# Expert weights, modulation and wide products of an adaLN block with attention and a mixture of experts, brought another way

### What is the reference?

```python
# x: (4, 512, 128) f32; c: (4, 128); wmod: (128, 768); E = 8 experts, H = 512, TOP_K = 2
mod = (silu(c) @ wmod).reshape(4, 6, 1, 128)
sa, ca, ga, sb, cb, gb = (mod[:, i] for i in range(6))
ga, gb = (2 * (g >= 0) - 1) * maximum(abs(g), 0.25)     # each of the two
h = layernorm(x) * (1 + ca) + sa
# q, k, v = h @ W.T + b; softmax within segments of 32 tokens, plus
# attention among the 16 first tokens of the segments, added to every token of each
x = x + ga * (attention(h) @ Wo.T + bo)
h = layernorm(x) * (1 + cb) + sb
g = softmax(h @ gate_w + gate_b); top_g, top_i = top_k(g, 2)
# for each token and each of its two experts e:
#   y = relu(h @ w1[e] + b1[e]) @ w2[e] + b2[e]
x = x + gb * (top_g[0] * y[0] + top_g[1] * y[1])
```

### Which lines change?

There are three parts. First, w1 no longer lies in SBUF: for each tile SyncE reads the expert's number into a register and copies its 128x512 weights (256 KB) from DRAM to one of four buffers, from the fourth tile on after the hidden product of four tiles back; this copy stands in SyncE's queue ahead of the tile's rows. ScalarE no longer copies weights. Second, the modulation rows of batches 1 to 3 go to DRAM and are read back spread over 128 partitions, instead of three products and three copies by ScalarE; batch 0 stays as it was. Third, products whose moving side is 256 or 512 columns wide are issued in pieces of 128 columns.

```diff
...
     RING = 16
+    AHEAD = 4
     WARM = 11
...
         xtT = ring("xtT", 2, [P, P])
-        w1_now = ring("w1_now", 2, [P, H])
+        w1_now = ring("w1_now", AHEAD, [P, H])
         relu = ring("relu", 2, [P, HC, P])
...
         y = ring("y", RING, [P, P])
-        y01 = [w1_sb[:, 2 * b:2 * b + 2].rearrange("p e h -> p (e h)").rearrange("p (t k d) -> p t k d", t=TPB, k=TOP_K)
+        y01 = [picks_sb[:, 2 * b:2 * b + 2].rearrange("p e h -> p (e h)").rearrange("p (t k d) -> p t k d", t=TPB, k=TOP_K)
                for b in range(B)]
         out_rows = [x_all[:, b] for b in range(B)]
+        mod_dram = nc.dram_tensor("mod_dram", (B, 4, P), F32, kind="Internal").ap()
         rows_dram = nc.dram_tensor("rows_dram", (EMPTY + P, ROW), F32, kind="Internal").ap()
...
             sp.dma_start(gate_b_sb[:], gate_b.partition_broadcast(P)).then_inc(small_in, 16)
-            sp.dma_start(w1_sb[:], w1.rearrange("e p h -> p e h")).then_inc(expert_in, 16)
+            sp.wait_ge(S["rows_ok"], 1)
+            sp.dma_start(mod_dram, mod_rows).then_inc(mod_out, 16)
+            sp.wait_ge(mod_out, 16)
+            for b in range(1, B):
+                sp.dma_start(modB[:, b], mod_dram[b:b + 1].broadcast_to([P, 4, P])).then_inc(modB_in[b - 1], 16)
             sp.dma_start(w2_sb[:], w2.rearrange("e (k p) d -> p e k d", p=P)).then_inc(expert_in, 16)
...
+            experts = [sp.alloc_register(f"sp_expert{i}") for i in range(4)]
             def load(j):
+                load_experts(sp, experts, j, 4)
+                e = sp.snap(experts[j % 4], min_val=0, max_val=E - 1)
+                if j >= AHEAD:
+                    sp.wait_ge(S["h_psum"], j - AHEAD + 1)
+                sp.dma_start(w1_now[j % AHEAD][:], w1[bass.ds(e, 1)].squeeze(0)).then_inc(w1_in[j % AHEAD], 16)
                 lo, hi = PLANS[PLAN_OF[j]]
...
-                pool.wait_ge(S["modB_ok"], b + 1)
+                if b:
+                    pool.wait_ge(modB_in[b - 1], 16)
                 if b == 0:
+                    pool.wait_ge(S["modB_ok"], 1)
                     pool.wait_ge(S["wvo_ok"], 1)
...
-            experts = [act.alloc_register(f"act_expert{i}") for i in range(4)]
-            def bring_w1(j):
-                load_experts(act, experts, j, 2)
-                e = act.snap(experts[j % 4], min_val=0, max_val=E - 1)
-                if j >= 2:
-                    act.wait_ge(S["h_psum"], j - 1)
-                nc.scalar.activation(w1_now[j % 2][:], w1_sb[:, bass.ds(e, 1), :].squeeze(1), ACT.Copy).then_inc(S["w1_ok"], 1)
             def features(j):
...
                     features(j + 2)
-                    bring_w1(j + 2)
                 if j:
...
                 if i == B + 1:
-                    act.wait_ge(expert_in, 32)
-                    bring_w1(0)
-                    bring_w1(1)
                     features(0)
...
+            def product(out, weights, moving, first=True, last=True):
+                width = moving.shape[-1]
+                for c in range(0, width, P):
+                    mm = nc.tensor.matmul(out[:, c:c + P], weights, moving[:, c:c + P], start=first and c == 0, stop=last and c + P == width)
+                return mm
             def token_rows(b):
...
                     pe.wait_ge(S["qT_ok"], b)
-                nc.tensor.matmul(BQ[0][:], WqT[:], hT[b % 3][:], start=True, stop=True).then_inc(S["q_psum"], 1)
+                product(BQ[0], WqT[:], hT[b % 3]).then_inc(S["q_psum"], 1)
                 if b:
                     pe.wait_ge(S["kT_ok"], b)
-                nc.tensor.matmul(BQ[1][:], WkT[:], hT[b % 3][:], start=True, stop=True).then_inc(S["k_psum"], 1)
+                product(BQ[1], WkT[:], hT[b % 3]).then_inc(S["k_psum"], 1)
...
-                nc.tensor.matmul(bank[:], select[:, b], mod_rows.rearrange("b g d -> b (g d)"), start=True, stop=True).then_inc(S["bcast_psum"], 1)
+                product(bank, select[:, b], mod_rows.rearrange("b g d -> b (g d)")).then_inc(S["bcast_psum"], 1)
...
                     load_experts(pe, experts, j, 2)
-                    pe.wait_ge(S["w1_ok"], j + 1)
+                    w1_j = w1_now[j % AHEAD]
+                    pe.wait_ge(w1_in[j % AHEAD], 16 * (j // AHEAD + 1))
                     pe.wait_ge(S["xtT_ok"], j + 1)
                     for k in range(HC):
-                        mm = nc.tensor.matmul(FG[u][:, k * P:(k + 1) * P], w1_now[u][:, k * P:(k + 1) * P], xtT[u][:],
+                        mm = nc.tensor.matmul(FG[u][:, k * P:(k + 1) * P], w1_j[:, k * P:(k + 1) * P], xtT[u][:],
                                               start=True, stop=True)
...
                     pe.wait_ge(S["y_ok"], TILES - 1 + (c - 6))
-                nc.tensor.matmul(SUM[c][:, 0:2 * P], denseT[:, b], b2_blocks[:, half].rearrange("g t d -> g (t d)"),
-                                 start=True, stop=False)
+                product(SUM[c], denseT[:, b], b2_blocks[:, half].rearrange("g t d -> g (t d)"), last=False)
                 pe.wait_ge(S["base_ok"], b + 1)
-                nc.tensor.matmul(SUM[c][:, 0:2 * P], ident[:], x2[:, b, half].rearrange("p t d -> p (t d)"), start=False, stop=False)
+                product(SUM[c], ident[:], x2[:, b, half].rearrange("p t d -> p (t d)"), first=False, last=False)
...
                 b, half = parts[c]
-                out_cols = SUM[c][:, 0:2 * P].rearrange("p (t d) -> p t d", t=2)
                 pe.wait_ge(y_in[c], 16)
...
                     pe.wait_ge(S["picks_added"], ADDED.index(c) + 1)
-                    mm = nc.tensor.matmul(out_cols, ident[:], xn[b][:, half], start=False, stop=True)
+                    mm = product(SUM[c], ident[:], xn[b][:, half].rearrange("p t d -> p (t d)"), first=False)
                 else:
-                    for k in range(TOP_K):
-                        mm = nc.tensor.matmul(out_cols, ident[:], y01[b][:, half, k], start=False, stop=k == TOP_K - 1)
+                    for t in range(TPB // 2):
+                        for k in range(TOP_K):
+                            mm = nc.tensor.matmul(SUM[c][:, t * P:(t + 1) * P], ident[:], y01[b][:, half.start + t, k], start=False,
+                                                  stop=t == TPB // 2 - 1 and k == TOP_K - 1)
                 mm.then_inc(S["sum_psum"], 1)
...
             pe.wait_ge(S["wT_ok"], 1)
-            nc.tensor.matmul(BV[0:B, :], siluT[:], wmod_sb[:, 2 * P:6 * P], start=True, stop=True).then_inc(S["mod2_psum"], 1)
+            product(BV[0:B], siluT[:], wmod_sb[:, 2 * P:6 * P]).then_inc(S["mod2_psum"], 1)
             nc.tensor.matmul(BT[1][:, 0:P], Wnat["v"], WoT[:], start=True, stop=True)
...
                     attention(i - 1)
-                if i == 0:
-                    pe.wait_ge(S["wvo_ok"], 1)
-                    spread_modulation(1, BT[1])
                 if i == B + 1:
...
                     bring(1)
-                    pe.wait_ge(expert_in, 32)
+                    pe.wait_ge(expert_in, 16)
                     step(0)
...
                     attention(i - 1)
-                if i == 1:
-                    pe.wait_ge(S["modB_ok"], 2)
-                    spread_modulation(2, BT[1])
                 if i + 1 < B:
...
+                if b:
+                    dve.wait_ge(modB_in[b - 1], 16)
                 dve.wait_ge(S["xc_ok"], b + 1)
...
```

More of the change, by code:

```diff
@@ L103, in adaln_block @@
         gate_b_sb = sb("gate_b_sb", [P, E])
-        w1_sb, w2_sb = sb("w1_sb", [P, E, H]), sb("w2_sb", [P, E, HC, P])
+        w2_sb, picks_sb = sb("w2_sb", [P, E, HC, P]), sb("picks_sb", [P, E, H])
         b1_rows = sb("b1_rows", [E * HC, P])
@@ L194, in adaln_block @@
             "plan_ok pad_ok gT_psum gT_ok inv_ok base_ok "
-            "xtT_psum xtT_ok w1_ok h_psum relu_ok out_psum y_ok picks_added sum_psum o_ok").split()
+            "xtT_psum xtT_ok h_psum relu_ok out_psum y_ok picks_added sum_psum o_ok").split()
         S = {n: sem(n) for n in names}
@@ L199, in adaln_block @@
         w_in, col_in, small_in, wmod_in, pads_in = (sem(n) for n in ("w_in", "col_in", "small_in", "wmod_in", "pads_in"))
-        expert_in = sem("expert_in")
+        expert_in, mod_out = sem("expert_in"), sem("mod_out")
+        modB_in = [sem(f"modB_in{b}") for b in range(1, B)]
         b1_in, b2_in = sem("b1_in"), sem("b2_in")
         rows_out = [sem(f"rows_out{b}") for b in range(B)]
+        w1_in = [sem(f"w1_in{i}") for i in range(AHEAD)]
         xt_in = [sem(f"xt_in{i}") for i in range(RING)]
@@ L512, in _ @@
                                          scale=SCALE, accum_out=ssum[u][0:NSEG, TPB:TPB + 1]).then_inc(S["expg_ok"], 1)
-                if i < 2:
-                    spread_modulation(i + 1, BT[1])
                 if i + 1 < B:
@@ L521, in _ @@
                     attention_features(0)
-                    spread_modulation(3, BV)
                 if gated:
@@ L591, in own_values @@
                     pe.wait_ge(S["fold_ok"], 1)
-                elif b == 1:
-                    pe.wait_ge(S["modB_ok"], B)
```

(2 more changed lines are left out.)

### What does the profiler show before the change?

One profiled execution on the slowest core, in us unless ns is written; L12 is line 12 of the kernel. 1 busy time (PEld: TensorE's weight loads), 2 busy tenths in 40 slices (PEclk: granted clock), 3 DMA queues, 4 the chain that ended last, 5 costly groups with the idle time before them and its releaser, 6 DMA issues.

```text
span 172.7 us, 4028 instructions
## 1 busy us (share of the span) xinstructions
PE 152.7 (88%) x1084; PEld 125.6 (73%) x1084; DVE 116.8 (68%) x546; ACT 82.6 (48%) x215; POOL 87.7 (51%) x119
## 2 busy tenths in 40 slices
PE   7679999998886765599799996999999999999993
PEld 2323567584875664399699995999999999964572
DVE  6567679597689988578976789865566556620062
ACT  2113674979875424546355563656566555510000
POOL 6230264420877878767777762455445545550000
PEclk9957999999999555569999999999999999999999
DMA  5999910000111011722653433221221001002984
GB/s 129 252 298 354 290 52 4 19 2 0 38 46 62 31 48 47 171 79 50 164 146 94 124 94 79 61 67 50 74 62 33 29 19 43 18 23 79 269 254 126
DMA packets 19830, 16.76 MB, mean 97 GB/s; under 512 B 3727, under 2 KB 16598, under 8 KB 19810
## 3 DMA queue, kind: packets, MB, share of 16 engines
q1 hardware_dynamic: 16434, 11.89, 25.0%
q0 software_dynamic: 2272, 4.24, 7.3%
q10 hardware_dynamic: 1104, 0.40, 0.9%
HBM read 10.64 MB, written 6.33 MB: 98 GB/s over the span
## 4 chain that ended last, share of the span: by engine, by line
PE 66%; POOL 10%; issue 7%; DVE 6%; DMA 5%; SPq 2%; ACT 1%; DVEq 0%; POOLq 0%
PE BQ L682 18%; PE BM L696 10%; PE BV L696 9%; POOL rows_dram L367 9%; DMA xc<-in_L_attn_Wo 3%; PE BQ L559 2%; PE BT L673 2%; DVE relu L1054 2%; PE BS L764 2%; PE BQ L562 1%; DMA rows_dram<-rows,slot 1%; PE BS L641 1%; DMA xt<-rows_dram 1%; PE BV L608 1%; PE BT L552 1%
## 5 line engine op out<-in xcount | busy, mean ns | idle before, releaser
L1054 DVE TENSOR_SCALAR relu<-BQ,b_cols 128x128 f32<-128x128 f32 x156 | 43.9, 343 | 24.1 <-PE BQ L682 23.3
L389 POOL DMA_INDIRECT y_dram<-y,xt x39 | 38.4, 984 | 29.8 <-ACT y L459 19.7
L682 PE MATMUL BQ<-xtT,w_now 128*128 128x128 f32 x312 | 43.2, 284 | 1.1 <-ACT xtT L453 0.7
L682 PEld LDWEIGHTS BQ<-xtT,w_now 128*128 128x128 f32 x312 | 39.6, 199 | 1.7 <-issue 1.6
L367 POOL DMA_INDIRECT rows_dram<-rows,slot x32 | 31.9, 998 | 16.6 <-issue 8.8
L449 ACT ACTIVATE w_now<-w_sb 128x512 f32 x39 | 24.4, 628 | 8.8 <-issue 8.4
L696 PE MATMUL BM<-w_sb,relu 128*128 x152 | 20.3, 276 | 2.5 <-DVE relu L1054 2.5
L696 PE MATMUL BV<-w_sb,relu 128*128 x160 | 21.3, 276 | 0.1
L453 ACT ACTIVATE xtT<-BT 128x128 f32<-128x128 f32 x39 | 10.8, 277 | 22.1 <-PE BT L673 21.8
L696 PEld LDWEIGHTS BM<-w_sb,relu 128*128 128x128 f32 x152 | 18.5, 192 | 3.0 <-issue 3.0
L696 PEld LDWEIGHTS BV<-w_sb,relu 128*128 128x128 f32 x160 | 19.4, 192 | 0.5 <-issue 0.5
(11 more groups left out here) (229 smaller groups left out, 245.9 us busy)
## 6 DMA issues: line engine op xcount, KB each, us to landing
xt<-rows_dram SPq DMA_DIRECT2D x39, 65.0 KB, 2.1
w_sb<-in_L_ffn_w SPq DMA_DIRECT2D x1, 2048.0 KB, 9.9
w_sb<-y_dram SPq DMA_DIRECT2D x8, 256.0 KB, 5.4
x_all<-in_L_attn_x SPq DMA_DIRECT2D x4, 256.0 KB, 5.2
out_x<-x_all SPq DMA_DIRECT2D x8, 128.0 KB, 1.8
y_dram<-y,xt POOLq DMA_INDIRECT x39, 2.3
rows_dram<-pad_rows SPq DMA_DIRECT2D x9, 65.0 KB
rows_dram<-rows,slot POOLq DMA_INDIRECT x32, 2.4
```

The costliest lines, as they stand in the source:

```text
L389: nc.gpsimd.indirect_dma_start(y_dram, bass.IndirectOffsetOnAxis(xt[i][:, DEST:DEST + 1].bitcast(U32), 0), y[i][:], None, bounds_check=N * ...
L682: mm = nc.tensor.matmul(FG[u][:, k * P:(k + 1) * P], w1_now[u][:, k * P:(k + 1) * P], xtT[u][:], start=True, stop=True)
L1054: ins = nc.vector.tensor_scalar(relu[u][:, k], FG[u][:, k * P:(k + 1) * P], b1_e[:, k:k + 1], 0.0, ALU.add, ALU.max)
```

### How long did it take before?

| What | Value |
|---|---|
| Median of 3 runs | 175.13 us (174.13 to 180.07) |
| The profiled execution's own time | 175.46 us |
| Its span in the profile | 172.7 us |
| PE, PE weight load busy | 152.7, 125.6 us |
| DVE, ScalarE, POOL busy | 116.8, 82.6, 87.7 us |
| Mean granted clock of TensorE | 0.92 |

### What was expected?

PE was taken to set the tile loop's pace at 1.90 us a tile. From 175.1 us: -3.4 before the loop, +2.3 at its start, +2.5 in it, -2.0 at the end, giving 174.5 us, range 170 to 181.

### Faster or slower?

New time over old: 1.078, so slower.

The changed kernel takes 188.06 us (187.64 to 189.46, 4 runs), the kernel before 176.84 us on the same chip (174.13 to 180.07, 4 runs). The ratio is 1.078, 95% interval 1.068 to 1.089: slower. The profiled execution took 187.64 us, its span is 185.8 us, against 172.7 us before. Some executions of every version have a lower granted clock near their end and take some per cent longer, so every ratio leaves them out (1.078 is not the quotient of the two medians), and of a profile that shows it only the lines before the sum are read.

A forecast was written before the change was run, and what follows sets the result against it.

The forecast's parts named there:

- the order of SyncE's queue in the tile loop: Tile loop: rows queue behind gated weight copies, arriving just in time; with the pad stores, +2.5 us together.
- a usual tile: Tile loop: two issues of 0.5, 2.1 to land and 0.5 behind 256 KB make 3.6 us, against 3.8.
- The pad stores: Tile loop: eight stores plus register loads take about 4.5 us, some 3 inside the stall at DVE's reciprocal.
- The rival: Tile loop: weights keep DMA queues busy, rows take 4.4 us, total 181 us; slower by over 2% had chance 0.26.
- Modulation by DMA: Before the loop: three spread products of 1.05 us each leave the chain, -3.0 us.
- Pieces: Products cut into 128 columns: perhaps -0.4 us at the query products, -2.7 at the sum, -2.0 kept there.
- Start of the loop: Loop start: a register load (0.74 us) and two weight copies issue before the second tile's rows, +2.3 us.
- ScalarE's copies: Tile loop: ScalarE's weight copy (0.63 us) is hidden behind PE, so its removal alone brings nothing.

### Why was the prediction wrong?

The kernel was predicted at 174.5 us, within 170 to 181, and took 188.06 us against 176.84, slower by a ratio of 1.078.

**The main cause, and the step that failed.** The prediction gave the order of SyncE's queue in the tile loop 2.5 us: rows would come "just in time, with a little loss". It measured 11.8 us (93.3 us from the first hidden product to the sum, 81.5 before). The mechanism was named, but its size was wrong. A tile's rows had been fetched up to 16 tiles ahead: for tiles 16 to 38 the issue stood 11.6 to 21.4 us ahead of the transposition that uses them. Now they stand in SyncE's queue behind a weight copy that waits for the hidden product of four tiles back, and PE needs them two tiles (3.8 us) after that: the issue stands 1.7 to 4.6 us ahead. SyncE waited at a weight copy 25 times, 23.9 us in all. With eight buffers instead of four, and the same traffic, the kernel took 176.5 us beside 175.4 of the kernel before, and the loop 81.5 us. With the weight copies issued from ScalarE's queue it took 177.2 us, and the loop 81.6. Both keep the weights in DRAM, so the cause is the coupling of the rows to the weight buffers, not the copies.

**Where the 2.5 us went wrong.** The sum set 3.6 us for a usual tile (two issues, landing, and half a microsecond for standing behind 256 KB) against the 3.8 us at hand. That half held: the rows land in 2.6 us in the median instead of 2.1. But the usual tile had no register load in it. SyncE loads eight row addresses between weights and rows every eighth tile, and from tile 9 on this took 1.7 to 1.8 us. The prediction had gone by the first such load of the kernel before, 0.74 us, and by half a microsecond at the pad stores; the later loads of eight in that same trace took 1.7 to 1.9 us. The Trainium skill, "Runtime: NRT & Kernel Launch", section "Instruction fetch mechanics", puts a `TENSOR_LOAD` at about 200 ns a register. The trace agrees roughly, though these loads read SBUF: 0.21 to 0.25 us a register in most loads of four and eight, less in the first ones (0.52 us for eight).

The pad stores were priced at 4.5 us with their register loads, 3 of them inside a stall that DVE's reciprocal makes anyway. That stall was 2.0 us. From the load of the pad addresses at 102.07 us to the issue of tile 17's rows at 112.45 SyncE took 10.4 us, since the wait until the pad stores had landed, the expert numbers (0.87 us) and the row addresses (1.67 us) come on top. The transpositions of tiles 16 and 17 came 4.1 and 2.1 us late, 4.2 us net of the old stall. The granted clock was 1.00 before the wait and 0.50 after it, so that the next group of products took 2.07 us instead of 1.06. Of the 21 tiles behind them 15 lost 0.1 to 1.2 us each, 6.0 us together, and 1.6 us were lost ahead of tile 15.

**The rival.** The way to the other side was said to be that weights keep the DMA queues busy, at 181 us. That was the smaller part. In a kernel that copies 2 KB of weights instead of 256 KB at the same place in the queue the loop still took 90.3 us, so 8.8 of 11.8 us are there without the traffic. The other 3.0 us go with rows that land in 2.6 us instead of 1.8. This split is rough, as two profiles of the same loop differ by 1.7 us (93.3 and 95.0). The traffic without the coupling costs the loop nothing: with eight buffers and with ScalarE's queue DMA shares of 0.66 and 0.68 gave the old pace. The Trainium skill, "DMA: Bandwidth & Descriptors", section "Anatomy of one DMA — SWDGE (gpsimd) path", says that DMA engines do not wait on semaphores and that the wait is the issuing sequencer's before it dispatches. The trace agrees: SyncE itself stood 23.9 us at gated weight copies, and with 2 KB copies, at a DMA share of 0.25, still 22.0 us, and the rows behind were not sent for meanwhile.

**Modulation by DMA.** Predicted -3.0 us, since three spread products of 1.05 us stood on the chain. With the pieces, the stretch up to POOL's first scattering shrank by 0.7 us, where 3.4 were forecast. With the modulation by DMA and the wide products in one piece, POOL's first scattering came 1.1 us earlier (41.70 us instead of 42.80, one profile each). PE had not waited during the first two of them by chance: they covered ScalarE's work on the next features (0.79 us), which PE then waited for. Taking a product off the chain gives back only what is left when the next wait behind it shows, here 0.2 us for each of the two and 0.7 for the third.

**Pieces.** Cutting wide products was predicted to bring 0.4 us in the attention and 2.7 at the sum (2.0 of them kept). It gave nothing: two pieces of 128 columns take 0.64 us where one product of 256 took 0.62, and query and key products take 2.05 us where the same pair in one piece takes 1.98. The estimate compared 0.62 us for 256 columns with 0.22 us for 128 in the tile loop and took the width for the reason. The trace of the kernel before spoke against it: later in the sum, where all weights are the identity, 256 columns take 0.43 us, and two pieces take 0.45. The 0.19 us more stand in both forms where the weights alternate between two matrices, so cutting cannot remove them. Why a change of weights costs that there and not in the tile loop stays open. The stretch at the end grew by 0.3 us instead of shrinking by 2.0.

**Start of the loop.** Predicted +2.3 us for the issues and register load ahead of the second tile's rows; the stretch from the first scattering to the first hidden product grew by 1.8. This term held.

**ScalarE's copies.** That their removal brings nothing by itself held too: with ScalarE's busy time in the stretch from 85 to 150 us down from 37.7 to 20.9 us, the kernel with eight buffers has the same loop of 81.5 us.

### What carries over to other kernels?

A queue is in order: a load that needs no gate, put behind one that does, inherits the gate, and its lookahead shrinks to that of the scarcest buffer in the queue. Before putting a gated load into a queue, count how far ahead the other loads in it ran, and what the longest block in it takes (here 4 to 5 us of pad stores and 1.8 us for a register load), not the median issue; either give the gated load another queue or so many buffers that the slack covers that block. To price a product taken off the chain, look at which wait its time had covered.

### What did the runs show of the hardware that was not expected?

- A register load from SBUF by SyncE's queue takes 0.9 to 1.0 us for four registers and 1.7 to 1.8 us for eight (in the changed kernel, the first ones less, 0.3 to 0.6 us). The latter is more than four DMA issues of 0.33 us, and nothing behind it is issued meanwhile.
- The float32 product of 128x128 by 128 columns started every 0.22 us in the tile loop, where the weights change each time, and every 0.22 us late in the sum, where they never change. Early in the sum, where they change after every second piece, it was 0.32 us. No run here explains it.
- A DMA share of 0.68 with 198 GB/s did not slow the loop: the rows took 3.5 instead of 2.1 us to land, and with enough lookahead the pace stayed 1.90 us a tile.
- Issuing the same copies from a second engine's queue did as much as deeper buffers in one queue: 177.2 us against 176.5, with ratios to the kernel before of 1.015 (1.002 to 1.027) and 1.012 (1.000 to 1.025).
